# A graph attention layer: the gathered rows are weighed tile by tile instead of five tiles at a time

### Which function is being tuned?

```python
xp = (x @ W).reshape(n, HEADS, C)                       # C = 32, 256 columns
alpha = leaky_relu(a_src[src] + a_dst[dst] + a_edge)    # one logit for each edge and head
m = segment_max(alpha, dst)
ea = exp(alpha - m[dst])
den = segment_sum(ea, dst)
msg = xp[src] * (ea / den[dst])[:, :, None]
out = segment_sum(msg, dst)
...
y = layernorm(x + out + bias) * gamma + beta
x = layernorm(x + y)
```

### Which lines change?

`weigh` issues one multiplication of 128x256 for each tile, where it issued one of 128x1280 for five tiles, and each adds one to the semaphore `weighted`. TensorE waits for this semaphore ahead of each tile, for the number of tiles up to that one, and no longer once in five tiles. The place of the five multiplications in VectorE's order, the ring and the gathers stay.

```diff
@@ TensorE @@
                     if t % STEP == 0:
                         pe.wait_ge(strip_ready, t // STEP + 1)
-                        pe.wait_ge(weighted, t // STEP + 1)
+                    pe.wait_ge(weighted, t + 1)
@@ VectorE, weigh(b) @@
                     dve.wait_ge(weight_ready, b // (SPAN_TILES // STEP) + 1)
-                    v = rows[:, at:at + n, 0:D].rearrange("p t (h c) -> p t h c", c=C)
-                    nc.vector.tensor_tensor(v, v, rows[:, at:at + n, D:XROW].unsqueeze(3).to_broadcast([P, n, HEADS, C]),
-                                            ALU.mult).then_inc(weighted, 1)
+                    for row in range(at, at + n):
+                        v = rows[:, row, 0:D].rearrange("p (h c) -> p h c", c=C)
+                        nc.vector.tensor_tensor(v, v, rows[:, row, D:XROW].unsqueeze(2).to_broadcast([P, HEADS, C]),
+                                                ALU.mult).then_inc(weighted, 1)
```

### What does the profiler show before the change?

One profiled execution on the slowest core, in us unless ns is written; L12 is line 12 of the kernel. 1 busy time (PEld: TensorE's weight loads), 2 busy tenths in 40 slices (PEclk: granted clock), 3 DMA queues, 4 the chain that ended last, 5 costly groups with the idle time before them and its releaser, 6 DMA issues.

```text
span 2294.2 us, 27465 instructions
## 1 busy us (share of the span) xinstructions
PE 1867.0 (81%) x8742; PEld 1525.2 (66%) x8742; DVE 944.3 (41%) x2460; ACT 480.4 (21%) x929; POOL 1709.8 (75%) x1677
## 2 busy tenths in 40 slices
PE   5999999998999999987477878777777877876875
PEld 4877777877877777875355656656665665665654
DVE  5221112121212111112266566656666656656665
ACT  1211211111221111211022222222222222122222
POOL 6777777777777777775777777777777777777770
PEclk9999999999999999998697888898798788789888
DMA  7565555555555555653444444444444444444441
GB/s 187 161 161 150 160 159 145 159 157 150 161 160 151 157 155 149 161 157 95 127 117 128 116 123 134 120 129 122 127 120 125 124 124 127 116 125 125 123 117 37
DMA packets 299640, 312.03 MB, mean 136 GB/s; under 512 B 190489, under 2 KB 246055, under 8 KB 299496
## 3 DMA queue, kind: packets, MB, share of 16 engines
q0 software_dynamic: 79776, 221.35, 35.5%
q1 hardware_dynamic: 218150, 87.19, 14.6%
q10 hardware_dynamic: 1570, 1.71, 0.3%
HBM read 282.60 MB, written 27.45 MB: 135 GB/s over the span
## 4 chain that ended last, share of the span: by engine, by line
POOL 24%; PE 11%; issue 8%; DVE 5%; DMA 4%; ACT 1%; DVEq 0%; POOLq 0%
POOL arena L751 24%; PE bank L845 9%; DMA arena<-xp_dram,srcT 4%; DVE arena L897 1%; PE bank L813 0%; DVE arena L923 0%; PE bank L819 0%; DVE arena L927 0%; ACT arena L867 0%; PE bank L825 0%; PE bank L826 0%; PE bank L827 0%; DVE arena L987 0%; DVE arena L989 0%; DVE arena L983 0%
## 5 line engine op out<-in xcount | busy, mean ns | idle before, releaser
L751 POOL DMA_INDIRECT arena<-xp_dram,srcT x831 | 910.7, 1096 | 271.4 <-issue 241.4
L256 POOL DMA_INDIRECT arena<-in_x,srcT x831 | 797.3, 959 | 261.4 <-issue 233.6
L845 PE MATMUL bank<-arena 128*128 128x264 f32 x2622 | 748.1, 438 | 42.8 <-DVE arena L897 42.5
L451 PE MATMUL bank<-arena 128*128 128x257 f32 x2622 | 672.0, 396 | 54.3 <-DMA arena<-in_x,srcT 51.9
L845 PEld LDWEIGHTS bank<-arena 128*128 128x128 f32 x2622 | 545.0, 218 | 147.7 <-issue 52.6
L451 PEld LDWEIGHTS bank<-arena 128*128 128x128 f32 x2622 | 486.8, 196 | 132.8 <-DMA arena<-in_x,srcT 70.7
L561 DVE TENSOR_TENSOR arena<-iota,relS 128x300 f32<-128x300 f32 x208 | 97.6, 471 | 520.2 <-PE bank L451 518.4
L897 DVE TENSOR_TENSOR arena<-arena 128x1280 f32<-128x1280 f32 x167 | 245.9, 1473 | 0.0
L819 PE MATMUL bank<-ident,arena 128*128 128x128 f32 x56 | 21.3, 381 | 141.8 <-DVE arena L927 141.7
L387 PEld LDWEIGHTS bank<-v_edge,arena 128*128 128x128 f32 x832 | 115.6, 201 | 6.9 <-ACT arena L496 0.7
L819 PEld LDWEIGHTS bank<-ident,arena 128*128 128x128 f32 x56 | 8.9, 159 | 162.8 <-DVE arena L927 162.3
(11 more groups left out here) (145 smaller groups left out, 1654.2 us busy)
## 6 DMA issues: line engine op xcount, KB each, us to landing
arena<-in_edge_attr SPq DMA_DIRECT2D x51, 512.0 KB, 4.9
arena<-adst_dram SPq DMA_DIRECT2D x896, 1.0 KB
arena<-in_x,srcT POOLq DMA_INDIRECT x831, 2.8
arena<-xp_dram,srcT POOLq DMA_INDIRECT x831, 2.8
arena<-seg_dram SPq DMA_DIRECT2D x56, 192.0 KB
xp_dram<-arena SPq DMA_DIRECT2D x49, 132.0 KB
x_bias_dram<-arena SPq DMA_DIRECT2D x49, 128.0 KB, 2.0
x_beta_dram<-arena SPq DMA_DIRECT2D x49, 128.0 KB, 2.9
```

The lines of the kernel that those rows point to most:

```text
L256: nc.gpsimd.indirect_dma_start(out=ring[:, r, t % BATCH, 0:D], out_offset=None, in_=x[:, :], in_offset=bass.IndirectOffsetOnAxis(ap=srcT[: ...
L451: last = nc.tensor.matmul(SUM[c % 3][:, 0:D + 1], strips[:, t % STRIPS, at:at + P], ring[:, r, t % BATCH, 0:D + 1], start=(t == OPENS[c]), ...
L751: nc.gpsimd.indirect_dma_start(out=rows[:, t % HELD, :], out_offset=None, in_=xp_dram[:, :], in_offset=bass.IndirectOffsetOnAxis(ap=srcT[: ...
L845: last = nc.tensor.matmul(SUM[c % 3][:, 0:XROW], strips1[:, t % SPAN_TILES, at:at + P], rows[:, t % HELD, :], start=(t == OPENS[c]), stop= ...
```

### How fast was the old version?

| | before |
|---|---|
| time, median of 3 runs | 2301.03 us (2298.28 to 2304.08) |
| the profiled execution's own time | 2296.06 us |
| its span | 2294.2 us |
| attention layer, first to last gather issued | 1080.1 to 2242.8 us |
| weighing, 128x1280 (L897) | 167 times, mean 1473 ns |
| one gather of this layer on GpSimd (L751), shortest / median / longest | 942 / 946 / 2267 ns |
| busy in 1300 to 2100 us: TensorE, VectorE, GpSimd | 614, 490, 626 us of 800 |

### What was expected?

The prediction took GpSimd's gathers to bound the attention layer: about 75 us freed from their holds, less a fifth for the chain between VectorE and TensorE, gives 2301 - 60 = 2241 us, range 2190 to 2295.

### Faster or slower?

Change in run time: -3.9%.

| | before | after |
|---|---|---|
| time, median of 4 runs | 2301.44 us | 2211.91 us (2207.28 to 2214.69) |
| ratio, 95% interval | | 0.961 (0.9586 to 0.9633) |
| span of the profiled execution | 2294.2 us | 2212.7 us |
| attention layer, start of the first gather to end of the last | 1163.6 us | 1078.2 us |
| from the end of the last gather to the end of the span | 50.4 us | 52.8 us |

The kernel became 3.9% faster. Of the 81.5 us between the two profiled executions, the stretch of the gathers gave 85.4; the stretch behind it grew by 2.4 us and the first gather came 1.6 us later. The medians are 89.5 us apart, because the profiled execution of the kernel before ran 5.4 us under its median and that of the changed kernel 2.7 us over its own.

What follows compares the result with a forecast made beforehand.

Steps and rivals of the forecast that it cites:

- The gathers set the pace: Attention layer: GpSimd's gathers run back to back, 1096 ns each, 831 filling 1163 us; about 114 us of that is stretch.
- A gather is held until the running instruction ends, not through the next one: GpSimd beside VectorE's two-SBUF-tile instructions: a held gather ends 0.82 us after that instruction, now waiting up to 0.43 us, before 1.5.
- the rival forecast of 2351 us: Weighing: gathers stay held through all five multiplications, whose extra 0.3 us x 167 lands on GpSimd; slower given 0.11.
- Each weighing holds GpSimd for 0.7 us before and 0.25 after, 75 us in all: GpSimd's gathers during the 167 weighings: each weighing's hold falls from 0.7 to 0.25 us, freeing about 75 us.
- VectorE pays 0.3 us per weighing: VectorE's weighing: five overlapping multiplications of 426 ns take about 1.77 us instead of 1.47, 0.9 us more per front.
- A fifth is taken off, because the chain between TensorE and VectorE will show: Fronts: of 2 us slack the faster gathers want 1.35, so the chain shows now and then; the gain becomes 60 us.
- TensorE starts after the first tile, which gives part back: TensorE's wait for the weighing: starting after the first tile returns part of VectorE's extra time; no size given.

### Why was the prediction right in its direction and its cause, and forecast too small a gain?

The main cause of the measured 89.5 us: GpSimd's gathers set the pace of the attention layer, and a gather begun while VectorE runs an instruction with two inputs in SBUF is held until that instruction ends. The long weighing lengthened 167 gathers by 111.1 us in all; cut into five, it lengthened 228 gathers by 19.8 us. With the long weighing left whole and as long as it was (1467 ns, before 1473), but its weights read from PSUM, so that it has one input in SBUF, the lengthening fell to 0.5 us and the time from 2299 to 2193 us.

Step by step:

- **The gathers set the pace.** Right. They ran back to back in every kernel, with no idle stretch over 0.32 us between two, and four kernels whose gathers took 86 to 106 us less ran 87 to 106 us shorter.
- **A gather is held until the running instruction ends, not through the next one.** Right, and the rival forecast of 2351 us, in which it stays held through all five, fell with it: 228 gathers begun during the five multiplications took 0.09 us more each on the mean and at most 0.27, in a weighing of 1.76 us. The prediction spoke of two SBUF tiles, but it drew nothing from their place, although the trace before shows that this is the condition: 37 gathers begun during instructions with one input in PSUM were lengthened by 0.1 us in all, 180 begun during other instructions with both inputs in SBUF by 14.3 us. The Trainium skill, page "SBUF — State Buffer", section "Who interferes with whom", says that a VectorE instruction with two SBUF inputs contends with a GpSimd instruction that reads SBUF, and that one with at most one does not, outside the modes that take both of VectorE's ports. The runs here agree (185 gathers begun during a weighing with its weights in PSUM were lengthened by 0.5 us). The gather takes its row indices from SBUF; that the reading of these is what waits was not tried by itself.
- **Each weighing holds GpSimd for 0.7 us before and 0.25 after, 75 us in all.** The first size was right (111.1 / 167 = 0.67), the second double the measured one (19.8 / 167 = 0.12). So the weighing's part was 91 us, where the prediction had 75. Why a gather waits for less than half of a short multiplication on the mean (0.09 of 0.42 us) was not taken apart. Of the 91 us, 5 went back at VectorE's other instructions with two SBUF inputs: they lengthened about as many gathers as before, 181 instead of 180, but by 19.4 us instead of 14.3, because more of these gathers began during the longest ones, the comparisons that build the strips and open a front (62 instead of 44).
- **VectorE pays 0.3 us per weighing.** Right: a group of five takes 1.76 us from start to end where the one took 1.47 (forecast 1.77). VectorE's busy time rose from 944 to 989 us, and no gather waited for that; at most it is part of the 2.4 us by which the work behind the last gather got longer, as far as the two profiles tell.
- **A fifth is taken off, because the chain between TensorE and VectorE will show.** Wrong: that chain cost at most the 2.4 us behind the last gather, and not 15. VectorE had the room, for its wait for gathered rows fell from 78 to 9 us between 1300 and 2100 us, and the gathers were never stopped for a free place in the ring: when a weighing began, at most 35 gathers had been started beyond the tiles already weighed, in a ring of 60. This term (15 us) and the hold after the change (16 us) are what made the forecast 60 us instead of 89.5; the 5 us that went back to the other instructions stood in no term, and the rest is within the spread of the runs.
- **TensorE starts after the first tile, which gives part back.** It gave nothing: with the multiplications split and TensorE still waiting for all five, the kernel took 2212.19 us, the changed kernel 2211.91, though TensorE waited 42 us for the weighing instead of 23.

### What carries over to other kernels?

Where GpSimd issues indirect DMAs back to back, compare the mean of one with an undisturbed one: the difference times their number (here 1096 less 945 ns, 831 times, some 125 us) is what is taken from them, and the timeline says what ran on VectorE meanwhile. Cutting a long instruction with two SBUF inputs lets the gathers through between the parts, but reading one input from PSUM, where the weights lay here anyway, removed the weighing's hold altogether (2193 us instead of 2212) and left VectorE's work as it was. A chain of waits put down to TensorE and VectorE does not prove that GpSimd has stopped setting the pace: look whether GpSimd ever stood still, and how long the work behind its last gather takes (52.8 us in the changed kernel, 50.4 before).

### What was not expected of the hardware?

- The multiplication of 128x1280 took 1473 ns on the mean with its weights in SBUF and 1467 ns with them in PSUM. So VectorE lost next to nothing where the gathers lost 0.67 us at each weighing.
- A gather that was held ends a fixed 0.82 us after the VectorE instruction, with 0.945 us for an undisturbed one. So it looks as if only its first eighth of a microsecond can be held. What VectorE started later did not touch it: the weighing begun at 1517.35 us in the kernel before ran on to 1518.84, and the gather in whose midst it began ended at 1518.26, 0.82 us behind the comparison for a strip that VectorE had begun earlier.
